# The stores of the down units, given out by ACT at two places inside the next pair

### What does this kernel compute?

```python
def _quant_weight(w):
    scale = jnp.clip(jnp.mean(jnp.abs(w)), EPS, None)
    wq = jnp.clip(jnp.round(w / scale), -1.0, 1.0) * scale
    return w + jax.lax.stop_gradient(wq - w)

def bitlinear(x, w):
    return jnp.einsum('btc,oc->bto', _quant_act(x), _quant_weight(w))
...
h = bitlinear(x, w_gate_up)         # w_gate_up 16384 x 2048
a, b = jnp.split(h, 2, axis=-1)
h = jax.nn.silu(a) * b
return bitlinear(h, w_down)         # w_down 2048 x 8192
...
x = x + 0.5 * _L0_ffn_ref(_layernorm(x, axis=-1), w_gate_up, w_down)
x = x + _L0_attn_ref(_layernorm(x, axis=-1), ...)
x = x + 0.5 * _L0_ffn_ref(_layernorm(x, axis=-1), w_gate_up, w_down)
```

### Which lines change?

The stores of pair j-1's units no longer go out together behind the first silus of pair j. The first unit's store is given out right behind the second magnitudes (and their `g1d` stores), ahead of the copies to `u3`; that of a second unit, where the pair has one, right behind the second row's sign, ahead of the first silus.

```diff
-                def unit_stores(j):
-                    for u in [item[1] for item in raw_items(j) if item[0] == "down"]:
+                def unit_stores(j, first_unit):
+
+                    units = [item[1] for item in raw_items(j) if item[0] == "down"]
+                    for u in units[:1] if first_unit else units[1:]:
                         kg, ct = u // 8, u % 8
                         e.wait_ge(S["pool"], at("pool", st, "us4", u))
...
                     if j > 0:
                         magnitude(j - 1, "2", U2, ("1", j - 1))
+                    if first and j > 0:
+                        unit_stores(j - 1, True)
                     for p in range(2):
                         e.wait_ge(S["pe"], at("pe", st, "M7", j, p))
...
                     if first and j + 1 < NJ:
                         sign(j + 1, 1)
+                    if first and j > 0:
+                        unit_stores(j - 1, False)
                     for p in range(2):
                         e.wait_ge(S["dve"], at("dve", st, "phi1", j, p))
...
                     if first:
                         if j + 1 < NJ:
                             row_store(j + 1, 0, "tern", j + 1, 0)
-                        if j > 0:
-                            unit_stores(j - 1)
                         for item in raw_items(j):
                             if item[0] != "gu":
                                 down_item(item)
...
                 if first:
-                    unit_stores(NJ - 1)
+                    unit_stores(NJ - 1, True)
+                    unit_stores(NJ - 1, False)
```

### What did one profiled run look like?

One profiled execution on the slowest core, in us unless ns is written; L12 is line 12 of the kernel. 1 busy time (PEld: TensorE's weight loads), 2 busy tenths in 40 slices (PEclk: granted clock), 3 DMA queues, 4 the chain that ended last, 5 costly groups with the idle time before them and its releaser, 6 DMA issues.

```text
span 6847.8 us, 85966 instructions; the slowest of 8 cores (6795.4 to 6847.8 us)
## 1 busy us (share of the span) xinstructions
PE 5814.3 (85%) x26057; PEld 2578.6 (38%) x26057; DVE 4552.2 (66%) x5790; ACT 2499.6 (37%) x3160; POOL 379.5 (6%) x262
## 2 busy tenths in 40 slices
PE   2129999888888889996988993299999999998899
PEld 0014444333333333442433441144444444444344
DVE  3747778888888777658775536855555555587733
ACT  5666665555554000107655642033333333300000
POOL 0000002333333000000000000000000000000000
PEclk6569999999999999997999996599999999999999
DMA  9988886877787769553686462022222222286934
GB/s 322 333 307 291 294 301 205 234 228 233 229 234 218 229 184 260 176 173 131 212 272 194 153 227 104 22 87 88 88 87 87 89 87 87 93 249 179 259 105 133
DMA packets 446291, 1280.90 MB, mean 187 GB/s; under 512 B 41024, under 2 KB 131472, under 8 KB 376208
## 3 DMA queue, kind: packets, MB, share of 16 engines
q1 hardware_dynamic: 239152, 865.34, 39.3%
q10 hardware_dynamic: 206688, 410.06, 19.7%
HBM read 983.74 MB, written 291.50 MB: 186 GB/s over the span
## 4 chain that ended last, share of the span: by engine, by line
PE 56%; DMA 18%; DVE 16%; issue 6%; ACT 3%; ACTq 1%; DVEq 0%; SPq 0%
PE pb L598 32%; PE pb L671 13%; PE pb L725 10%; DMA adn<-wst 5%; DMA wraw<-wgu 4%; DMA gst<-g1d 3%; DVE gst L1123 2%; DVE u L1011 1%; DVE ta L957 1%; ACT wraw L1802 1%; DMA x1d<-otmp 1%; DMA xs<-x_cT 1%; DVE gmax L995 1%; DVE u L1002 1%; DVE sx L1033 1%
## 5 line engine op out<-in xcount | busy, mean ns | idle before, releaser
L598 PE MATMUL pb<-blk,sx 128*128 128x512 f16 x6144 | 1405.7, 381 | 83.9 <-DVE u L1002 44.5
L671 PE MATMUL pb<-qb,aring 128*128 128x512 f16 x6144 | 1356.4, 384 | 91.9 <-DVE qb L1144 35.3
L598 PE MATMUL pb<-blk,tb 128*128 128x512 f16 x4096 | 932.3, 381 | 57.3 <-ACT u L1543 57.0
L598 PE MATMUL pb<-blk,ta 128*128 128x512 f16 x4096 | 930.4, 380 | 2.0 <-DVE cols L934 0.8
L671 PEld LDWEIGHTS pb<-qb,aring 128*128 128x128 fp8e4 x6144 | 604.9, 99 | 843.5 <-issue 138.8
L598 PEld LDWEIGHTS pb<-blk,sx 128*128 128x128 f16 x6144 | 598.4, 98 | 832.3 <-issue 130.8
L598 PEld LDWEIGHTS pb<-blk,tb 128*128 128x128 f16 x4096 | 399.6, 98 | 557.5 <-issue 86.8
L598 PEld LDWEIGHTS pb<-blk,ta 128*128 128x128 f16 x4096 | 399.1, 98 | 496.2 <-issue 24.6
L995 DVE TENSOR_TENSOR gmax<-pb,gmax 128x512 f32<-128x512 f32 x512 | 354.3, 692 | 324.4 <-ACT pb L1500 286.1
L1531 ACT ACTIVATE c<-pb 128x512 f32<-128x512 f32 x256 | 150.0, 594 | 851.7 <-PE pb L598 843.2
L1123 DVE TENSOR_TENSOR gst<-gst,q2t 128x512 f32<-128x512 f32 x512 | 351.0, 686 | 68.5 <-DMA gst<-g1d 67.5
(11 more groups left out here) (202 smaller groups left out, 6553.7 us busy)
## 6 DMA issues: line engine op xcount, KB each, us to landing
raw<-wgu SPq DMA_DIRECT2D x128, 1024.0 KB, 8.8
raw<-wdn SPq DMA_DIRECT2D x128, 1024.0 KB, 6.7
gst<-g1d SPq DMA_DIRECT2D x512, 256.0 KB, 5.1
aring<-adn SPq DMA_DIRECT2D x224, 512.0 KB, 5.1
wraw<-wgu ACTq DMA_DIRECT2D x64, 1024.0 KB, 10.5
wraw<-wgu SPq DMA_DIRECT2D x64, 1024.0 KB, 10.5
g1d<-c ACTq DMA_DIRECT2D x256, 256.0 KB, 4.2
g1d<-u ACTq DMA_DIRECT2D x256, 256.0 KB, 2.4
```

What stands on the lines that cost most here:

```text
L598: m = e.matmul(out=pb[bank + p][:], lhsT=w[:, i * 128:(i + 1) * 128], rhs=BLK(i, b, p), start=start and i == 0, stop=stop and i == 7, skip ...
L671: m = e.matmul(out=pb[c][:], lhsT=ARING(n)[:, k * 128:(k + 1) * 128], rhs=QB(p, role, k), start=(k == 0), stop=(k == 31))
```

### What were the times without the change?

| | us |
|---|---|
| median of 3 runs | 6869.48 |
| the three runs | 6869.48, 7133.73, 6847.90 |
| profiled execution, its own time | 6849.37 |
| its span (slowest core) | 6847.8 |
| spans of the 8 cores | 6795.4 to 6847.8 |
| busy in the span: PE, DVE, ACT, POOL | 5814.3, 4552.2, 2499.6, 379.5 |

### Faster or slower?

Faster: a run takes 0.72% less time than it did.

The changed kernel took 6815.77 us (median of 7 runs, 6797.23 to 6830.43). Against the kernel before on the same chip the ratio is 0.9928, 95% interval 0.991 to 0.9946: 0.72%, or about 49 us, faster.

What follows compares the result with a forecast made beforehand. It took VectorE-TensorE handovers, held by the down ternary's store wait, to bound the unit-making pairs. About 80 us of waits go, 70% as time (56 us), less 6 us issuing: minus 50 from about 6855, 6805 us, range 6768 to 6858.

Steps and rivals of the forecast that it cites:

- The chain: First gate/up stage, 40 pairs: the down ternary's store wait delays VectorE, then TensorE; TensorE stood 77.8 us in 800 us shown.
- The stores land before the ternary asks; ACT does not block on POOL: Pair shown: landings about 1722.5 and 1725.5, ternary ready 1726.2; POOL's chain ends 1712.9; about 80 of 84.6 us waits go.
- place one: New issue place of the first unit's store, about 1712.5 in the pair shown, just before copies ahead of the second sign.
- I take 70% of it as time: First gate/up stage: of about 80 us of waits removed, 56 us shorten the kernel, since other VectorE-TensorE handovers bind next.
- The sum: Unit-making pairs of the first gate/up stage: 56 us gained less 6 us for issuing, net minus 50 us.
- The total forecast: Whole kernel: net minus 50 us from about 6855, giving 6805 us; 0.97 chance of staying within 2%.
- I charge 0.15 us a pair: ACT's issuing before the copies M4 needs: up to about 0.95 us a store, mostly hidden, charged 6 us in all.
- The strongest way to the other side: Place one holds M4's copies 1 us in each of 40 pairs, stores land no sooner: plus 40 us, 6895 us.

### Why the prediction came out as it did

**Main cause.** The gain came from VectorE's unit ternary no longer waiting for the store of the unit two before. Before, that wait was 79.8 us (mean of the 8 cores) and now it is 1.3; the stretch in which units are made went from 1107.1 to 1034.4 us, by 73 us. With the stores given out later than before, behind the unit signs, the wait rose to 187.8 us and the stretch to 1193.4, the kernel by 0.9%, though ACT was then as free ahead of the unit signs as in the changed kernel. With the stores early and 80 us of idle copies put into ACT at their old place the stretch took 1031.2 us, and the kernel 6798.98 against 6872.78 for the kernel before, timed beside it. So the landing of the store was the cost, and ACT's time for giving it out was not. The Trainium skill says in "DMA: Bandwidth & Descriptors", section "Issuing engines are not separate DMA queues", that transfers from ScalarE, SyncE or GpSimd run on the same 16 DMA engines. The trace agrees in so far as the two queues do not run apart: with the DMA engines' share going from 0.7-0.8 to 0.9, a raw load of SyncE's queue took 8.5 to 9.6 us to land (medians by core, 7.0 to 7.4 before), and became what ACT waits for.

**The chain (VectorE's hole delays its sum L1002, and by the second silu ACT's copy L1543, and TensorE stands for both): right.** TensorE's waits for these two were 44.5 and 57.0 us on the slowest core before, and 0 and 23.3 after.

**"The stores land before the ternary asks; ACT does not block on POOL": right but for a little.** Two of eight cores show more than 1 us of wait for the store (2.2 and 7.3), and the copies behind place one wait for POOL, mostly 0.4 us at a time, 3 to 8 us in all on each core.

**"I take 70% of it as time" (of 80 us of wait that go, 56 shorten the kernel): too low, the first step that failed.** Measured, 73 us of shorter stretch for 78.5 us of wait, 93%. The reason given, that other handovers between VectorE and TensorE bind next, was half right: TensorE's wait for VectorE's sum L1047 rose from 30 to 37 us (means of the cores), but the larger part of what came next stands behind a load. ACT's unit sign waited for its raw tile 58 to 101 us on each core, where it was at most 13.5. What TensorE feels of it is its wait for the copies that follow that sign in ACT's order: nothing before, 12.5 us after (mean of the cores). On a second chip, where the sign waited 112 to 152 us and TensorE 47 us for those copies, 98.4 us of wait gave 66 us, 67%. Both chips together put the term between two thirds and nine tenths; that the raw loads set it was not tested by a run of its own.

**The sum ended at the stage: the second step that failed, and the larger one.** It had no term for what follows, and so put it at nothing without a reason. The down stage (the next one, which multiplies with the weights just made) became 20 us longer (862.8 to 882.6), and 24 us on the second chip (866.0 to 889.6). The gain of 73 less 20 is 53, near the 49 that the ratio gives. The two profiled executions themselves lie 43 us apart (medians of the spans), the first unit coming 11.5 us later in the second; the kernel before moved there by 14 us between its own two. The total forecast, 50 us off 6855 to 6805, is near the 6815.77 measured by luck, because the two misses cancel. Counted from the median of 6869.48 the forecast was 64 us, just more than the interval allows (0.54% to 0.9%, 37 to 62 us).

**What the down stage's loss hangs on.** In seven profiles and half of an eighth, of this kernel, the one before and their variants, the neighbours 0+1, 2+3, 4+5 and 6+7 give 30 pairs. Where the two of a pair began the stage 11 to 20 us apart (16 pairs) it took 853 to 870 us, the mean of the two; where they began within 8 us (14 pairs) it took 874 to 900. The distance and the kernel go together for the most part: all 14 of the second kind come from kernels with stores moved ahead, and 12 of the first from kernels without; but the other four of the first come from kernels with stores moved ahead, and they too took 853 to 861 us. Within one execution of the changed kernel, cores 0 and 1 (19.7 us apart) took 860 and 852 us, and cores 6 and 7 (0.3 us apart) 901 and 900; VectorE waited for its own stores of the stage 23 us on cores 0 and 1 and 46 to 59 on the other six. The Trainium skill states in "HBM Reference", section "Specifications (TRN2)", that the two cores of a pair share the bandwidth of their memory; the rows agree in that only the neighbour's distance orders the lengths (correlation -0.88; the six other regular ways to pair the eight cores give -0.02 to -0.37). In the kernel before the pairs came to the stage 13 to 18 us apart; in the changed one seven of eight pairs came within 8 us. That the waits for raw tiles let the later core catch up is argued, not shown, and setting the distance by hand was not tried. Nor does the last down stage of the program bear on it: there 27 of 28 pairs began 9 to 29 us apart, and the lengths (836 to 862 us) do not follow the distance. So the pay-back is measured, and its cause stays open.

**"I charge 0.15 us a pair" for issuing at place one: no run shows it.** The charge was for TensorE waiting for ACT's copies behind the store's new place. A store holds ACT's queue for 0.40 us there (median on every core) instead of 0.40 to 0.88 at the old place, and TensorE's wait for the copies behind it was 0.7 us on one core and absent on the others. With both stores behind the second sign instead the stretch was 10 us shorter, but on a chip whose scale was not measured with the changed kernel, which itself moved by 25 us between two chips. Some 8 of the 10 us stand in TensorE's wait for the copies behind the unit sign (4.6 us against 12.5), which is not that place. The term stays open, between 0 and 10 us, and nearer to 0 by these rows.

**The strongest way to the other side**, the stores landing too late for the ternary all the same and the copies held by 1 us in each pair: neither happened. From issue to landing a store took about as long as before (8.3 to 10.0 us by core, 9.6 to 10.0 before), but in the pairs shown it went out 14.2 us before the ternary instead of 10.3.

### What carries over to other kernels?

A store that gives a double buffer back belongs where its data are ready in the issuing engine's order, with the landing time (here 8 to 10 us) counted back from the moment the buffer is asked for; the issue cost is read separately, and here it was worth next to nothing, as the issuing engine had time to spare there. Where a pair of cores runs the same program out of one memory, look at the stages behind the one that was made faster: their length can hang on how far apart the two cores arrive. A forecast that stops at the end of its stage has left out a term.

### What did the runs show of the hardware?

- Two neighbouring cores that began the first down stage (DMA share 0.7) within 8 us of each other needed 874 to 900 us for it (mean of the two), 11 to 20 us apart 853 to 870. Over other pairings of cores there is hardly any such relation (-0.02 to -0.37 against -0.88), and in the last down stage none was seen.
- Giving out one and the same DMA took ACT's queue 0.40 to 0.88 us at the median, by core, behind the store of the next row (16 cores of two chips; up to 2.5), and 0.40 us on each of 16 cores at the two earlier places (up to 2.8).
- With the same bytes moved in less time (DMA share 0.9 instead of 0.8) the 1 MB raw loads of the unit stretch landed in 8.5 to 9.6 us instead of 7.0 to 7.4 (medians by core), the stores in 8.3 to 10.0 instead of 9.6 to 10.0.
- The unit stretch of one kernel differed by 19 us (before) and 25 us (changed) between two chips, as much as a third of the gain.
